# Paired first-row scan units, prefix states formed by matrix products, and new places in a decoder layer

## The diff under test

In the first row (`PAIRED` = 32 units) GpSimd adds the product of an even unit to that of the odd unit behind it, and one transfer adds the pair to `ACC`; the other rows keep a transfer per unit, and all counts of transfers are adjusted. TensorE forms the prefix states itself, with six products per group instead of three, summed in PSUM, and VectorE's two adds and two semaphores go. The three tables of places are new in every step; the units keep their order, and the last step has none instead of one (the tables are cut here to the head of one and one line).

```diff
 STEP_UNITS = [
-    [(('r', 0), 0), (('r', 1), 3), (('r', 2), 2), (('r', 3), 1), (('a', 0, 0), 3), (('a', 0, 1), 0),
-     (('a', 0, 2), 0), (('a', 0, 3), 1), (('a', 0, 4), 1), (('a', 0, 5), 0), (('a', 0, 6), 1),
-     (('a', 1, 0), 1), (('a', 1, 1), 0), (('a', 1, 2), 1), (('a', 1, 3), 1), (('a', 1, 4), 3),
-     (('a', 1, 5), 0), (('a', 1, 6), 1), (('a', 2, 0), 0), (('a', 2, 1), 1), (('a', 2, 2), 1),
+    [(('r', 0), 0), (('r', 1), 4), (('r', 2), 0), (('r', 3), 1), (('a', 0, 0), 1), (('a', 0, 1), 0),
+     (('a', 0, 2), 3), (('a', 0, 3), 0), (('a', 0, 4), 2), (('a', 0, 5), 1), (('a', 0, 6), 2),
+     (('a', 1, 0), 0), (('a', 1, 1), 1), (('a', 1, 2), 0), (('a', 1, 3), 1), (('a', 1, 4), 1),
+     (('a', 1, 5), 1), (('a', 1, 6), 1), (('a', 2, 0), 0), (('a', 2, 1), 1), (('a', 2, 2), 1),
      (('a', 2, 3), 1), (('a', 2, 4), 1), (('a', 2, 5), 1), (('a', 2, 6), 1), (('a', 3, 0), 1),
      (('a', 3, 1), 1), (('a', 3, 2), 1), (('a', 3, 3), 1), (('a', 3, 4), 1), (('a', 3, 5), 1),
      (('a', 3, 6), 1)],
-    [(('r', 0), 1), (('r', 1), 2), (('r', 2), 0), (('r', 3), 1), (('r', 4), 0), (('r', 5), 3), (('r', 6), 0),
-     (('r', 7), 1), (('r', 8), 2), (('f', 0, 0), 0), (('f', 0, 1), 1), (('f', 0, 2), 1), (('f', 0, 3), 0),
+    [(('r', 0), 1), (('r', 1), 2), (('r', 2), 0), (('r', 3), 2), (('r', 4), 0), (('r', 5), 2), (('r', 6), 0),
...
-    [(('t', 0), 1), (('t', 1), 0), (('t', 2), 0), (('t', 3), 0)],
+    [(('t', 0), 0), (('t', 1), 0), (('t', 2), 0), (('t', 3), 0)],
...
+PAIRED = 1 * UNITS
+
+
+def transfers(u):
+
+    return u // 2 + 1 if u < PAIRED else PAIRED // 2 + u + 1 - PAIRED
...
-        y_summed = signal("y_summed", 16 * UNITS)
+        y_summed = once("y_summed")
+        pair_added = once("pair_added")
...
-        kv_step = signal("kv_step", GROUPS)
-        kv_ready = signal("kv_ready", GROUPS)
...
                 for r in (R.free_at(*key), R.drained_at(b, "kfT", g), R.drained_at(b, "v", g)):
                     pe.wait_ge(*r)
                 for c in range(TT - 1):
-                    last = pe.matmul(o[:, c * P:(c + 1) * P], at["kfn"][:, c, :], at["v"][:, c, :],
-                                     start=True, stop=True)
+                    for past in range(c + 1):
+                        last = pe.matmul(o[:, c * P:(c + 1) * P], at["kfn"][:, past, :], at["v"][:, past, :],
+                                         start=past == 0, stop=past == c)
                 last.then_inc(R.full(*key), 1)
...
-                    pe.wait_ge(*kv_ready.at(b, g + 1))
+                    pe.wait_ge(*R.drained_at(b, "kv", g))
...
                 pool.wait_ge(*hc_done.at(0, u + 1))
                 if n == 0:
                     pool.wait_ge(*y_init.at(b, 2 * h + 2))
-                if u:
-                    pool.wait_ge(*y_summed.at(0, 16 * u))
-                pool.dma_start(ACC[accumulator(u)][:, :, :], w, accum_op=ALU.add).then_inc(y_summed.sem, 16)
+                if u < PAIRED:
+                    if n % 2 == 0:
+                        return
+                    pool.tensor_tensor(w, w, W[(u - 1) % 4][:, :, :], ALU.add).then_inc(pair_added, 1)
+                    pool.wait_ge(pair_added, u // 2 + 1)
+                if transfers(u) > 1:
+                    pool.wait_ge(y_summed, 16 * (transfers(u) - 1))
+                pool.dma_start(ACC[accumulator(u)][:, :, :], w, accum_op=ALU.add).then_inc(y_summed, 16)
...
                 dve.wait_ge(*dbu_done.at(0, u + 1))
                 dve.wait_ge(*da_ready.at(0, u + 1))
                 if u >= 4:
-                    dve.wait_ge(*y_summed.at(0, 16 * (u - 3)))
+                    if u - 4 < PAIRED and u % 2 == 0:
+                        dve.wait_ge(pair_added, (u - 4) // 2 + 1)
+                    else:
+                        dve.wait_ge(y_summed, 16 * transfers(u - 4))
                 dve.tensor_tensor_scan(flat(W[u % 4]), flat(decay_of(u)), flat(PB[:, u % 2:u % 2 + 2, :]), 0.0,
                                        ALU.mult, ALU.add).then_inc(scan_done.sem, 1)
...
                 kv = R.bank(b, "kv", g)[:, 0:3 * P].rearrange("p (c d) -> p c d", c=TT - 1)
                 dve.tensor_tensor(kvb, kv, HONES[:, :].unsqueeze(1).broadcast_to([P, TT - 1, P]), ALU.mult)\
                    .then_inc(R.drained(b, "kv", g), 1)
-                dve.wait_ge(*R.drained_at(b, "kv", g))
-                dve.tensor_tensor(kvb[:, 1, :], kvb[:, 1, :], kvb[:, 0, :], ALU.add).then_inc(kv_step.sem, 1)
-                dve.wait_ge(*kv_step.at(b, g + 1))
-                dve.tensor_tensor(kvb[:, 2, :], kvb[:, 2, :], kvb[:, 1, :], ALU.add).then_inc(kv_ready.sem, 1)
...
-                    dve.wait_ge(*y_summed.at(f, 16 * N * (t // 2 + 1)))
+                    dve.wait_ge(y_summed, 16 * transfers(f * UNITS + N * (t // 2 + 1) - 1))
...
-                dve.wait_ge(*y_summed.at(f))
+                dve.wait_ge(y_summed, 16 * transfers((f + 1) * UNITS - 1))
```

## The program it belongs to

```python
# attention, 16 heads of 32, q and k feature-mapped; chunks of CHUNK=64 (the kernel takes 128)
kv = jnp.einsum('bhncd,bhnce->bhnde', kc, vc)
kv = jnp.cumsum(kv, axis=2)                       # prefix states: sums over the chunks before
kv = jnp.concatenate([jnp.zeros_like(kv[:, :, :1]), kv[:, :, :-1]], axis=2)
inter = jnp.einsum('bhncd,bhnde->bhnce', qc, kv)
...
# mixer: state (4, 512 channels, 16)
def step(state, inp):
    d, b, c, u = inp
    dA = jnp.exp(d[..., None] * A)
    state = state * dA + (d * u)[..., None] * b[:, None, :]
    y = jnp.einsum('bdn,bn->bd', state, c)        # sum over the 16 states
    return (state, y)
...
y = y + D[None, :, None] * x
y = y * silu(z)
```

## Baseline

| | |
|---|---|
| median of 3 executions (lowest, highest) | 1080.6 us (1070.07, 1393.93) |
| profiled execution: time, span of the trace | 1076.89 us, 1075.1 us |
| mean granted TensorE clock, share of full | 0.859 |
| busy share: TensorE, VectorE, ScalarE, GpSimd | 79%, 80%, 57%, 43% |
| GpSimd product with C, `W<-W,CROW`, x128 | mean 2.536 us |
| GpSimd issue of an adding transfer, x128 | mean 0.885 us |
| issue to landing of an adding transfer, x128, median | 4.8 us |
| VectorE input product and scan of a unit | mean 1.223 us and 2.286 us |

### One profiled run, no edit

One profiled execution on the slowest core, in us unless ns is written; L12 is line 12 of the kernel. 1 busy time (PEld: TensorE's weight loads), 2 busy tenths in 40 slices (PEclk: granted clock), 3 DMA queues, 4 the chain that ended last, 5 costly groups with the idle time before them and its releaser, 6 DMA issues.

```text
span 1075.1 us, 11886 instructions
## 1 busy us (share of the span) xinstructions
PE 845.5 (79%) x3970; PEld 459.1 (43%) x3970; DVE 858.4 (80%) x1051; ACT 615.6 (57%) x919; POOL 457.1 (43%) x280
## 2 busy tenths in 40 slices
PE   5466875748389888997968798996988789988787
PEld 1232552423154344554444334553454335564243
DVE  5877786687878998778697997769798888784863
ACT  3778647996326876344456767353646766524442
POOL 0253445446444543454435634445516645461010
PEclk8688876857689899986888899997889889988799
DMA  9488788996843554674443754474624666762000
GB/s 313 157 220 217 204 202 220 256 240 164 195 89 71 127 141 94 134 174 116 107 89 68 163 132 98 106 169 97 169 49 89 135 130 139 175 146 40 1 10 30
DMA packets 57120, 147.20 MB, mean 137 GB/s; under 512 B 7938, under 2 KB 8322, under 8 KB 57060
## 3 DMA queue, kind: packets, MB, share of 16 engines
q0 software_dynamic: 18432, 67.12, 32.5%
q1 hardware_dynamic: 38628, 79.32, 23.1%
HBM read 74.96 MB, written 4.35 MB: 74 GB/s over the span
## 4 chain that ended last, share of the span: by engine, by line
DMA 30%; PE 25%; DVE 21%; issue 13%; ACT 7%; POOL 4%; POOLq 0%; DVEq 0%; SPq 0%; ACTq 0%
DMA ACC<-W 28%; PE bank L749 9%; PE bank L961 5%; DVE W L1748 4%; DVE PB L1740 3%; PE bank L977 3%; POOL W L1587 2%; DVE U L1696 2%; PE bank L778 2%; DVE HAM L1898 2%; DVE ARENA L1890 1%; DVE BST L1673 1%; PE bank L855 1%; PE bank L797 1%; PE bank L877 1%
## 5 line engine op out<-in xcount | busy, mean ns | idle before, releaser
L1587 POOL TENSOR_TENSOR W<-W,CROW 128x1024 f32<-128x1024 f32 x128 | 324.6, 2536 | 210.0 <-DVE W L1748 163.7
L1748 DVE TENSOR_TENSOR_SCAN W<-DEC,PB 128x1024 f32<-128x1024 f32 x125 | 285.8, 2286 | 7.1 <-DMA ACC<-W 2.6
L1595 POOL DMA_DIRECT2D ACC<-W x128 | 113.3, 885 | 265.6 <-DMA ACC<-W 244.6
L1740 DVE TENSOR_TENSOR PB<-DU,PB 128x1024 f32<-128x1024 f32 x128 | 156.6, 1223 | 41.4 <-PE PB L917 37.3
L1208 ACT ACTIVATE DEC<-DT,ACOL 128x511 f32<-128x511 f32 x250 | 160.4, 711 | 43.5 <-DVE W L1748 43.4
L961 PE MATMUL bank<-W,ARENA 128*128 128x512 fp8e4 x512 | 130.2, 400 | 0.0
L917 PE MATMUL PB<-BC,ID 96*128 96x512 bf16 x128 | 51.4, 430 | 58.1 <-DVE W L1748 57.9
L778 PE MATMUL bank<-IDF,ARENA 128*128 128x128 f32 x384 | 55.2, 289 | 39.8 <-DVE ARENA L1686 11.2
L1308 ACT ACTIVATE ARENA<-bank,SDQ 128x512 f32<-128x512 f32 x64 | 43.5, 686 | 62.3 <-PE bank L961 62.2
L1155 ACT ACTIVATE ARENA<-bank 128x512 f32<-128x512 f32 x56 | 32.5, 593 | 77.9 <-PE bank L797 37.3
L961 PEld LDWEIGHTS bank<-W,ARENA 128*128 128x128 bf16 x512 | 46.6, 101 | 66.1 <-issue 24.4
(11 more groups left out here) (187 smaller groups left out, 1372.8 us busy)
## 6 DMA issues: line engine op xcount, KB each, us to landing
ACC<-W POOLq DMA_DIRECT2D x128, 512.0 KB, 4.8
CROW<-c_rows SPq DMA_DIRECT2D x128, 256.0 KB, 3.7
W<-in_wffn SPq DMA_DIRECT2D x27, 512.0 KB, 7.0
X<-in_wffn SPq DMA_DIRECT2D x21, 512.0 KB, 6.3
X<-in_x SPq DMA_DIRECT2D x7, 1024.0 KB, 8.7
out_dram<-X SPq DMA_DIRECT2D x16, 256.0 KB, 2.1
X<-in_ctxT SPq DMA_DIRECT2D x4, 512.0 KB, 4.8
ARENA<-in_x SPq DMA_DIRECT2D x1, 1024.0 KB, 5.5
```

Of the source, the lines that this page charges most:

```text
L1587: pool.tensor_tensor(w, w, CROW[u % 2][:, :].unsqueeze(1).broadcast_to([P, 2, L]), ALU.mult)\
L1595: pool.dma_start(ACC[accumulator(u)][:, :, :], w, accum_op=ALU.add).then_inc(y_summed.sem, 16)
L1740: dve.tensor_tensor(into, du, rows, ALU.mult).then_inc(dbu_done.sem, 1)
L1748: dve.tensor_tensor_scan(flat(W[u % 4]), flat(decay_of(u)), flat(PB[:, u % 2:u % 2 + 2, :]), 0.0, ALU.mult, ALU.add).then_inc(scan_done.se ...
```

## Timing with the edit

The edit saved 2.9% of the run time.

The kernel after takes 1043.93 us (median of 4 executions, 1040.32 to 1045.08); the kernel before, beside it, 1077.07 us (median of 4 executions, of which one, disturbed, took 1393.93 us and is left out of the ratio; the other three took 1070.07 to 1080.6 us). The ratio is 0.971, with a 95% interval of 0.9667 to 0.9754: faster, by about 31 us (26 to 36 us by the interval).

The account below looks back on a forecast made before the run. Adding transfers set GpSimd's pace in the first row, with VectorE's own work the bound afterwards. From 1080.6 us, 18 us of VectorE idle time and 7 us for the prefix states come off: 1055.6 us, predicted as 1055, between 1030 and 1080.

Parts of the forecast that it names:

- GpSimd's own time for a pair: First row: a pair takes GpSimd 13.7 us before, about 8.5 us after, with the landing hidden behind the next pair.
- the 80 us: First row: over 16 pairs, GpSimd's shorter time would free some 80 us of the chain, little of which can be had.
- 113.8 us of waits: First row: GpSimd waited 113.8 us for adding transfers, 33 times, about 3.4 us a unit, which set its pace.
- 18 us of VectorE's idle time come back in the first row: Of VectorE's 45 us idle in the 200 us from 100 us, 18 us come back as units stand closer.
- VectorE's own work then the bound: After 18 us of idle time come back, VectorE's own work is the bound.
- VectorE's own wait for transfers, only 2.6 us: Sign that little of the some 80 us can be had: VectorE itself waited only 2.6 us for these transfers.
- the queue that follows GpSimd's products: C rows, weights and residual rows come through this queue, so engines get inputs sooner and units can stand closer.
- Of the 19.4 us taken from VectorE 7 us count: Prefix states over 16 groups take 19.4 us from VectorE; 7 us count, as TensorE and VectorE are nearly full later.
- 18.9 us of new products on TensorE: Prefix states: TensorE gets about 18.9 us more products, as many again, and loses 17.7 us of waits.
- The new places are counted as nothing: All steps: the new tables of places add nothing to the forecast gain.
- The other side: TensorE's 18.9 us all stand on the path, new places only fit a first row giving back little: about 1090 us.

## Review

### Why the prediction was right, and where its terms were off

The prediction was 1055 us, from 1030 to 1080, faster; measured were 1043.93 us, about 31 us less than the kernel before. The direction and the range held, and so did the mechanism: transfers that pace the first row, and time taken from VectorE. The forecast was 11 us too high for two reasons. Its sum started from 1080.6 us, the median of three executions of the kernel before, 5 us above the 1075.5 us of 20 later ones. And it gave a gain of 25 us: it priced the time taken from VectorE too low and left the new places at nothing.

**The main cause.** The transfers that add a unit to the accumulator went one after another and set the pace of the whole first row: they were 65.9% of the chain of work that ended last, from 96 us to the row's end; halving their number lifted that bound, and only then did VectorE's freed time and the new places count in that row. In the traces the first mixer add, the end of the first row's work, moved from 313.6 to 286.4 us, 27.2 of the 36.6 us between the two profiled executions. With one transfer a unit put back in the kernel after, it came at 313.1 us and the kernel took 1066.2 us; with the pairing alone it came at 303.9 us and the kernel took 1063.9 us. The other 9.4 us are in steps 1 to 3, and come with the prefix states.

**GpSimd's own time for a pair: right.** The prediction had a pair of units take 13.7 us of GpSimd before and about 8.5 us after, with the landing hidden behind the next pair. Where GpSimd had its inputs in time, the kernel after shows just that: the issues of two successive pair transfers stand at 130.23 and 138.65 us, 8.4 us apart. The timeline of GpSimd (start us, length us):

```profile
130.23 0.88 POOL L1608 DMA_DIRECT2D ACC<-W  x1 [0.30 <-POOL W L1604]
130.83 5.09 POOL L1595 TENSOR_TENSOR W<-W,CROW 128x1024 f32<-128x1024 f32 x2
136.00 2.35 POOL L1604 TENSOR_TENSOR W<-W 128x1024 f32<-128x1024 f32 x1
138.65 0.88 POOL L1608 DMA_DIRECT2D ACC<-W  x1 [0.30 <-POOL W L1604]
```

Between the issues stand two products, one add (2.35 us) and 0.30 us of waiting, for the add alone and not for the earlier transfer. It is not the pace of the row: from the first to the last of the 16 pair transfers (62.31 to 234.00 us) a pair took 11.4 us, since GpSimd now waited for VectorE's scans. Before, two units took 13.5 us (32 transfers, 56.20 to 266.07 us). So the last transfer of the row was issued 32 us earlier, not 80; that little of the 80 us could be had, the prediction had said. (Of the 113.8 us of waits that it gave to the first row, 13.0 us are those of the second row's units, which changes none of its terms by much.)

**"18 us of VectorE's idle time come back in the first row": close in size, not for the reason given.** From 55 us to the first mixer add, and from there to the first mixer add of the last row; the kernel before, then the kernel after (start:end us, length, busy us and instructions of PE, PEld, DVE, ACT and POOL, granted clock, DMA share, GB/s):

```profile
55.00:313.58 258.58, 168.95 (x726) 96.89 (x724) 198.06 (x183) 176.19 (x253) 127.56 (x80) 0.76 0.79 205
313.58:994.75 681.17, 583.78 (x2871) 320.23 (x2872) 568.14 (x675) 379.80 (x568) 316.57 (x191) 0.90 0.52 118
```

```profile
55.00:286.39 231.39, 161.00 (x739) 94.58 (x738) 191.03 (x174) 172.84 (x250) 151.78 (x81) 0.79 0.69 193
286.39:958.15 671.76, 578.26 (x2956) 322.82 (x2955) 559.42 (x649) 380.70 (x569) 314.55 (x191) 0.93 0.53 120
```

In the first row VectorE's idle time fell from 60.5 to 40.4 us, by 20.2 us, and its busy time by 7.0 us; together they are the 27.2 us. But the prediction set the 18 us against the transfers alone, and these bring less: pairing alone gave 9.7 us of the first row, the prefix states 7.3 us more on top of it (0.5 us without it), and the new places, counted at nothing, 10.1 us on top of both (nothing without the pairing). That the size came out so near is in part luck. Nor was VectorE's own work then the bound: it still stood idle for 40.4 of 231.4 us, and its scans and input products are 21.5% of the chain of the row, beside 16.1% of one group of TensorE's products and several of ScalarE's.

The prediction took VectorE's own wait for transfers, only 2.6 us, as a sign that they cost little. That wait did not tell what they cost, because the pace reached VectorE under other names. The prediction named the queue that follows GpSimd's products; one place in the kernel before shows it. The timeline there (start us, length us, idle time before and what ended it):

```profile
166.16 0.88 POOL L1595 DMA_DIRECT2D ACC<-W  x1 [1.85 <-DMA ACC<-W]
...
166.76 2.66 POOL L1587 TENSOR_TENSOR W<-W,CROW 128x1024 f32<-128x1024 f32 x1
...
169.82 0.93 SPq L653 DMA_DIRECT2D X<-in_wffn  x2
...
175.79 2.53 ACT L1341 ACTIVATE X<-X,MAGICC,GAI 128x1024 f32<-128x1024 f32 x2 [5.75 <-DMA X<-in_wffn]
...
178.86 1.11 PE L778 MATMUL bank<-IDF,ARENA 128*128 128x128 f32 x4 [7.74 <-ACT ARENA L1155]
...
183.42 0.69 DVE L1785 TENSOR_TENSOR ARENA<-bank,CAUSAL 128x512 f32<-128x512 f32 x1 [9.16 <-PE bank L833]
```

GpSimd waits for a transfer and issues the next at 166.16 us; its product ends at 169.42 us; SyncE's queue, which held a load of a C row for that product, issues the weight loads behind it at 169.82 us; ScalarE stands 5.75 us for the weights; TensorE waits 7.74 us for a copy that ScalarE had behind them; VectorE waits 9.16 us for TensorE. In the kernel after no such wait of VectorE is longer than 4.3 us from 50 to 287 us. And where VectorE was given time without the pairing, it ran into the transfers directly: with the states alone it waited 10.4 us for them from 55 to 330 us, and with the states and the new places 20.7 us.

**"Of the 19.4 us taken from VectorE 7 us count": mis-sized.** This is the term that was most off. The prediction set 18.9 us of new products on TensorE against the freed time. The products cost 13.9 us, and VectorE's busy time, by the rows above, fell by 7.0 us in the first row and by 8.7 us in steps 1 to 3, with its idle time in these steps as before (113.0 and 112.3 us): between the two traces nearly all of these 15.7 us showed in the time. Of the 19.4 us, the adds in the first row took 8.3 us and those of the later steps 11.2 us; kernels with the states on TensorE took 670.0 us for steps 1 to 3 on average, those without 681.5 us. TensorE's busy time in these steps fell, from 583.8 to 578.3 us, though it had more products, at a granted clock of 0.93 for 0.90. In the first row the states brought 7.3 us with the pairing and the places of before, and 14.5 us with the new places. With VectorE's adds put back into the kernel after, it took 1067.9 us, 24 us more; the adds took 23.5 us there, and TensorE waited 31.9 us for the states, for 10.0 us.

**"The new places are counted as nothing": wrong by about 5 us.** With the places of before the kernel took 1048.6 us, with those of after 1043.9 us, and with those of after in the first step alone 1043.3 us. So they pay in the first row only: 10.1 us there, of which some 3 us go again in steps 1 to 3. They show in the kernel's time only on top of both other parts: with the pairing and VectorE's adds the kernel took 1067.9 us with the new places and 1063.9 us with those of before, and the intervals of the two ratios overlap.

**The other side** (1090 us, with TensorE's new products all on the path and little back in the first row) did not come near: every kernel with the states on TensorE was faster than the kernel before (1043.3 to 1066.2 us, beside 1075 us).

The kernel lets the transfers into its accumulators go one at a time. The Trainium skill's page "DMA: Bandwidth & Descriptors" (Rules for kernel authors) says that of an accumulating DMA and another one writing the same bytes meanwhile an addition can be lost, and to wait for the earlier one's semaphore. No run here lets two overlap; the traces show what the wait costs, 113.8 us of GpSimd's time in 33 waits before.

The mean granted TensorE clock rose from 0.859 to 0.887 of full, and from 0.76 to 0.79 in the first row (from 55 us to its end). The clock does not make the first row's gain: with the states alone it was 0.79 there too, and the row ended at 313.1 us, while with the pairing, the new places and VectorE's adds it was 0.76, as before, and the row ended at 300.8 us. Nor do the weights land clearly sooner now that fewer transfers share the DMA engines: from 55 us to the end of the row the median time from issue to landing was 6.5 us before and 6.9 us after for one group of weight loads, 6.3 and 5.7 us for the other.

What stays open: in steps 1 to 3 the clock was 0.92 to 0.94 with the states on TensorE and 0.90 to 0.92 without, so there the clock and VectorE's freed time can't be told apart. That the path through SyncE's queue was the way in which the pace reached VectorE is read from the trace; it was not cut by itself. And pairing does two things at once: it halves the transfers, and it frees an even unit's buffer of `W` when the pair is added and no longer when its transfer lands. No run takes the two apart; in the kernel before the scans waited 2.6 us for these buffers.

### What to carry to other kernels

One serial resource can hold a whole stage even where the busiest engine hardly waits for it by name, because an engine with time to spare does the waiting: look at its share of the chain in that stage (65.9% here), and ask which in-order queues stand behind it. As long as it holds, work taken from other engines brings next to nothing in that stage (0.5 us here, of 8.3 us taken from VectorE); once it is lifted, savings that showed nothing there begin to count, so parts of a change that meet at one bound are to be tested together as well as singly. Small on-chip adds before a transfer are a cheap way to halve the number of serial transfers, if their engine has the time: here 38 us more of GpSimd's adds bought 27 us at the end of the first row, together with the other parts. And take the time to start from out of enough executions: here a median of three was 5 us off, a sixth of the gain.

### What the runs showed of the hardware

A VectorE add of two 128x128 tiles in on-chip memory took 0.29 us, or up to 3.11 us when GpSimd had a product under way. Two adds in a row in the kernel before, VectorE's lines and then GpSimd's product beside them (start us, length us):

```profile
235.88 0.29 DVE L1779 TENSOR_TENSOR ARENA<-ARENA 128x128 f32<-128x128 f32 x1
236.21 3.11 DVE L1781 TENSOR_TENSOR ARENA<-ARENA 128x128 f32<-128x128 f32 x1
```

```profile
236.51 2.65 POOL L1587 TENSOR_TENSOR W<-W,CROW 128x1024 f32<-128x1024 f32 x1
```

The second add took 3.11 us and ended at 239.32 us, 0.16 us after the product (239.16 us). So it is throughout the kernel before: 26 of its 32 adds took 0.29 us, none of them beside such a product, and the other six took 0.70 to 3.11 us, each beside one, and ended 0.15 or 0.16 us after it. These six make 11.8 of the 19.4 us. The scans, with one input in PSUM, took 2.286 us on average in the kernel before and in the one after. The Trainium skill's page "SBUF — State Buffer" (Summary: rules for kernel authors) says that a VectorE instruction with two inputs in SBUF (the on-chip memory) and a GpSimd instruction that reads SBUF don't run side by side: the second one to issue blocks until the first is done. The trace agrees that the add waits, with 3.11 us for 0.29 us; in five of the six the product had begun first, while the add shown here is recorded 0.30 us ahead of its product. What the 32 adds cost thus hangs on what GpSimd is doing beside them: 19.4 us in the kernel before, 23.4 us with the pairing alone, for the same instructions.
